# Expert numbers read into a ring of eight registers, four at a time, in place of one block load of twelve every eight tiles

## What was changed

The registers of each engine become a ring of eight, one per tile modulo 8. In every step whose slot is 3 or 7 modulo 8, after fc1 of the step has been issued (TensorE) or its bias added (VectorE), the engine reads the numbers of the next four tiles into the other half of the ring. There is no read at the head of a block any more. The last steps, 60 to 80, are written as one straight run in place of three; they still hold the same work. In all there are 20 reads of four numbers on each engine in place of 10 reads of twelve. ScalarE's steps take the new argument and do not call it, since ScalarE reads no expert numbers.

```diff
+REFILL = 4
...
-            def read(first):
-
-                if table is None:
-                    return []
-                eng.load(table_regs[eng], table[0:1, bass.ds(first, EARLIER + ROWS_RING)])
-                return table_regs[eng]
-
-            def expert(loaded, k):
-                return eng.snap(loaded[k], min_val=0, max_val=EXPERTS - 1)
-
-            def straight(first, steps):
-                loaded = read(first)
+            def refill(s, slot):
+
+                if table is not None and (not isinstance(s, int) or s + 1 < TILES) and slot % REFILL == REFILL - 1:
+                    at = (slot + 1) % ROWS_RING
+                    eng.load(table_regs[eng][at:at + REFILL], table[0:1, bass.ds(s + 1, REFILL)])
+
+            def expert(slot):
+                return eng.snap(table_regs[eng][slot % ROWS_RING], min_val=0, max_val=EXPERTS - 1)
+
+            def straight(steps):
                 for s in steps:
                     step(s, lambda k, ring: divmod(s + k, ring), lambda k: 0 <= s + k < TILES,
-                         lambda k: expert(loaded, s + k - first),
-                         lambda k: finishing(s + k))
+                         lambda k: expert(s + k), lambda k: finishing(s + k), lambda: refill(s, s))
 
             def turns(start, count):
                 with eng.Fori(0, count) as turn:
-                    loaded = read(turn * ROWS_RING + (start - EARLIER))
                     for u in range(ROWS_RING):
...
-                        step(turn * ROWS_RING + (start + u), at, lambda k: True, lambda k, u=u: expert(loaded, EARLIER + u + k),
-                             lambda k: None)
-
-            straight(0, range(-1, HEAD))
+                        step(turn * ROWS_RING + (start + u), at, lambda k: True, lambda k, u=u: expert(start + u + k),
+                             lambda k: None, lambda u=u: refill(turn * ROWS_RING + (start + u), start + u))
+
+            straight(range(-1, HEAD))
             if routed:
                 routed()
             turns(HEAD, PLAIN_TURNS)
-            for at in range(FINISH_FROM, TILES, ROWS_RING):
-                straight(at - EARLIER, range(at, TILES + 3 if at + ROWS_RING >= TILES else at + ROWS_RING))
+            straight(range(FINISH_FROM, TILES + 3))
...
-            table_regs[dve] = [dve.alloc_register(f"dve_expert{j}") for j in range(EARLIER + ROWS_RING)]
+            table_regs[dve] = [dve.alloc_register(f"dve_expert{j}") for j in range(ROWS_RING)]
...
                     dve.tensor_tensor(hb[:, ring, :], bank[ring][:, :], b1[:, bass.ds(e, 1), :].rearrange("p o f -> p (o f)"),
                                       ALU.add).then_inc(hb_ready, 1)
+                refill()
...
-            table_regs[pe] = [pe.alloc_register(f"pe_expert{j}") for j in range(EARLIER + ROWS_RING)]
+            table_regs[pe] = [pe.alloc_register(f"pe_expert{j}") for j in range(ROWS_RING)]
...
                     pe.matmul(bank[ring][:, :], xdT[:, ring, :], w1[:, bass.ds(e, 1), :].rearrange("p o f -> p (o f)"),
                               start=True, stop=True).then_inc(fc1_ps, 1)
+                refill()
```

More of the change, by code:

```diff
@@ L1044, in results, with step @@
                 copy(of_image(res, n), there[:, P:P + HW]).then_inc(res_ready, 1)
-            def step(s, at, inside, expert, finish):
+            def step(s, at, inside, expert, finish, refill):
                 ring = at(0, 2)[1]
```

## The computation

```
x = x + conv4x4(groupnorm(x));  t = to_tokens(x)
t = t + attention(layernorm(t))
t = t + ffn(layernorm(t))
def ffn(x):                                  # 4096 tokens, 8 experts, top 2
    logits = x @ router_w.T + router_b
    topk_val, topk_idx = top_k(logits, 2);  weights = softmax(topk_val)
    h1, h2 = split(x @ fc1_w[e].T + fc1_b[e])      # 128 -> 2 x 256, for each chosen expert e
    return sum(weights[e] * ((silu(h1) * h2) @ fc2_w[e].T + fc2_b[e]))
```

## Where the time went without the edit

| what | value |
|---|---|
| time, median of 3 runs | 435.21 us |
| profiled execution's own time / its span | 429.95 us / 428.0 us |
| granted TensorE clock, mean over the span | 0.927 |
| TensorE matmul busy, whole span | 350.0 us (82%) |
| VectorE busy | 300.6 us (70%) |
| GpSimd busy | 232.0 us (54%) |
| fc1 matmuls (line 1839), 156 of them | 82.5 us busy |
| register loads of line 446, each engine | 10 |

### Profiler output for the unedited kernel

The page is one execution under the profiler, slowest core; times in us unless marked ns, Lnnn a source line. Parts: engine busy times, 40 slices in busy tenths (PEclk is TensorE's granted clock), DMA queues, the critical chain, the costliest instruction groups (busy, mean ns, idle before and its releaser), DMA issues.

```text
span 428.0 us, 9222 instructions
## 1 busy us (share of the span) xinstructions
PE 350.0 (82%) x2621; PEld 244.8 (57%) x2622; DVE 300.6 (70%) x801; ACT 229.3 (54%) x606; POOL 232.0 (54%) x318
## 2 busy tenths in 40 slices
PE   0787789999999999987877339889999989999721
PEld 0686445777777667765554215556666666676410
DVE  4854647888888988878755436777777777799741
ACT  1365246677777677665664114445655555556421
POOL 4281313333334557768767733767777755545640
PEclk9999769999999999999998658999999999999855
DMA  7955686556666767665411211223322332458242
GB/s 228 276 155 172 172 196 191 164 162 188 188 192 188 201 180 213 177 211 168 129 32 51 76 56 44 81 77 87 97 85 84 115 92 74 123 150 255 84 148 80
DMA packets 60375, 60.37 MB, mean 141 GB/s; under 512 B 7624, under 2 KB 51792, under 8 KB 60336
## 3 DMA queue, kind: packets, MB, share of 16 engines
q1 hardware_dynamic: 55792, 50.55, 41.3%
q0 software_dynamic: 4544, 9.35, 6.6%
HBM read 35.96 MB, written 23.90 MB: 140 GB/s over the span
## 4 chain that ended last, share of the span: by engine, by line
PE 44%; DVE 16%; DMA 10%; POOL 9%; issue 8%; SPq 6%; ACT 4%; DVEq 2%; POOLq 0%; ACTq 0%
PE score_pair L1839 10%; POOL rows_d L758 5%; PE bank L1851 5%; PE bank L1624 5%; SPq L548 4%; DMA parts_d<-qk_parts 3%; DVE x_all L1483 3%; PE bank L1834 3%; PE bank L1631 3%; DVE neg_max L1323 3%; DMA qk_rows<-parts_d 2%; PE score_pair L1579 2%; PE bank L1682 2%; PE bank L1677 2%; PE max_pair L1598 2%
## 5 line engine op out<-in xcount | busy, mean ns | idle before, releaser
L1323 DVE TENSOR_REDUCE neg_max<-max_pair 128x4 f32<-128x1024 f32 x64 | 78.2, 1222 | 38.6 <-PE max_pair L1598 38.4
L859 POOL DMA_INDIRECT results_d<-qk_parts,y_index x78 | 81.1, 1040 | 43.0 <-issue 18.6
L1839 PE MATMUL score_pair<-w,x_all 128*128 x156 | 82.5, 611 | 0.0
L938 ACT ACTIVATE probs<-score_pair 128x1024 f32<-128x1024 f32 x64 | 65.5, 1023 | 27.6 <-PE score_pair L1584 27.2
L758 POOL DMA_INDIRECT rows_d<-ln_all,slot x64 | 64.5, 1007 | 17.7 <-issue 13.5
L1065 ACT ACTIVATE x_all<-x_all 128x256 f32<-128x256 f32 x78 | 32.5, 416 | 65.9 <-DVE x_all L1483 65.9
L1851 PEld LDWEIGHTS bank<-w,x_all 128*128 128x128 f32 x312 | 46.8, 191 | 36.1 <-issue 36.1
L1483 DVE TENSOR_TENSOR x_all<-score_pair,b 128x512 f32<-128x512 f32 x78 | 53.8, 690 | 15.0 <-PE score_pair L1839 12.9
L1851 PE MATMUL bank<-w,x_all 128*128 x312 | 47.5, 275 | 0.1
L1500 DVE TENSOR_TENSOR x_all<-x_all 128x256 f32<-128x256 f32 x78 | 33.2, 426 | 19.3 <-ACT x_all L1065 19.3
L1364 DVE TENSOR_SCALAR ln<-tok,mv,rs 128x128 f32<-128x128 f32 x64 | 30.9, 526 | 12.0 <-POOL rs L822 9.3
(11 more groups left out here) (168 smaller groups left out, 660.4 us busy)
## 6 DMA issues: line engine op xcount, KB each, us to landing
qk_rows<-parts_d SPq DMA_DIRECT2D x128, 128.0 KB
parts_d<-qk_parts SPq DMA_DIRECT2D x32, 256.0 KB
x_all<-rows_d SPq DMA_DIRECT2D x78, 64.5 KB
qk_rows<-results_d SPq DMA_DIRECT2D x16, 256.0 KB, 3.1
x_all<-in_x_dram SPq DMA_DIRECT2D x4, 512.0 KB, 6.9
parts_d<-qk_parts SPq DMA_DIRECT2D x16, 128.0 KB
b<-in_L_ffn_fc_b_dram SPq DMA_DIRECT2D x8, 256.0 KB, 5.0
out_dram<-ln_all SPq DMA_DIRECT2D x16, 128.0 KB
```

Of the source, the lines that this page charges most:

```text
L859: pool.indirect_dma_start(results_d, bass.IndirectOffsetOnAxis(ap=y_index[:, ring:ring + 1], axis=0), y_sb[:, ring, :], None).then_inc(y_o ...
L938: nc.scalar.activation(probs[:, 2 * p:2 * p + 2, :, :].rearrange("p o a t -> p (o a t)"), score_pair[:, :, :].rearrange("p o t -> p (o t)" ...
L1323: dve.tensor_reduce(neg_max[:, (r + ahead) % RING, :, :, p], max_pair[:, :, :].rearrange("p o (a j) -> p o a j", a=HALVES), AX.X, ALU.max, ...
L1839: pe.matmul(bank[ring][:, :], xdT[:, ring, :], w1[:, bass.ds(e, 1), :].rearrange("p o f -> p (o f)"), start=True, stop=True).then_inc(fc1_ ...
```

## On the chip

The edit saved 1.2% of the run time.

The changed kernel takes 428.62 us (median of 6 runs, 426.6 to 430.73), the kernel before 432.95 us (median of 6, with the three told above). The ratio is 0.9884, 95% interval 0.9846 to 0.9923: 1.16% or 5.0 us faster (the two medians are 4.3 us apart), clear of the measurement's uncertainty, and inside 2%.

The account below looks back on a forecast made before the run. TensorE was taken to set the pace, held up at block heads by VectorE's twelve-register reads. Savings of 7.0 us less about 0.7 for unhidden reads gave net 6.3, 435.2 to 428.9 us, range 425 to 434.

Parts of the forecast that it names:

- The price of a head, 1.03 us: At each block head, VectorE's twelve-register read delays gated values; three tiles take 5.94 us where 4.91 would do.
- The new reads are nearly free: Inside the steps, twenty shorter reads per engine hide behind VectorE's bias addition (0.7 us) and TensorE's fc1 matmuls (0.88 us).
- The 0.7 us set aside for reads that don't hide: Across the steps, about 0.7 us of the 7.0 us gain was expected back from new reads left uncovered.
- the rival: Each read costs 0.9 us and stops its engine: up to 18 us against 7 gained, 446 us; slower by over 2%: 0.06.
- The read ahead of step 0, 0.4 us: Before the first tile of the second part, the register read gets shorter, saving 0.4 us.
- Head 12, 0.9 us: At the block head at step 12, removing the register reads saves 0.9 us.
- Heads 52 and 60, 1.8 us: At the block heads at steps 52 and 60, removing the reads saves 1.8 us together.
- Heads 68 and 76, 1.3 us: At the block heads at steps 68 and 76, where VectorE has more to do, the saving is 1.3 us together.
- GpSimd as a brake on heads 20, 28 and 36, 0.5 us: At these block heads GpSimd, behind and coupled by a ring of eight results, takes 0.5 off about 3.1 us.
- Head 44 gives nothing net: At the block head at step 44 nothing is saved: TensorE already waits 0.92 us for rows and would only wait longer.

## Afterwards

### Why the prediction was right, and which of its terms missed

The kernel got 1.16% faster (ratio 0.9884, interval 0.9846 to 0.9923; 428.62 us), and 428.9 us had been forecast. That the two times lie 0.3 us apart is luck: the forecast took 6.3 us off 435.2 us, the median of three runs, and with three more the kernel before stands at 432.95 us. What can be compared is the step, 6.3 us forecast and 5.0 us measured. In what follows a head is named by its step, and the stretch of the tiles is the time from VectorE's first fc1 bias addition to its last.

**The main cause:** at the head of every block of eight tiles VectorE had to read twelve registers, 0.91 us, before it could add the first bias; TensorE, which otherwise ran without a gap at 1.64 us a tile, got the gated values late. The change moved the reads into the steps, where they hide. Three tiles across a head took 5.89 to 6.13 us in the loop before and 4.93 to 5.07 after, with 4.91 as TensorE's pace: about 1 us for each of the five heads 20 to 52. TensorE's own read of twelve ran beside VectorE's: it ended sooner, but with VectorE's reads alone moved into the steps a head still cost 0.5 to 0.8 us.

Point by point:

- **The price of a head, 1.03 us, and its cause: right.** Measured 0.93 to 1.20 us for each of the loop heads 20 to 52, and 0.70 us for head 60. With TensorE's reads alone moved into the steps the loop heads stayed as they were (5.89 to 6.12 us across three tiles), so VectorE's read was the one that ended last. That TensorE's read has a price of its own at these heads was not in the forecast.
- **The new reads are nearly free: right, and freer than forecast.** A read of four takes 0.35 us on VectorE. It moved the fc2 bias addition behind it by 0.19 us and the gating not at all, since VectorE waited 0.28 us for ScalarE there anyway. Five tiles with a read among them take 8.13 to 8.17 us, 8.16 before. The 0.7 us set aside for reads that don't hide weren't needed, and the rival, that a read costs 0.9 us whatever its count and stops its engine, fell. The Trainium skill, in "DMA: Bandwidth & Descriptors", section "Latency and other measured facts", gives about 600 ns as the floor of a `tensor_load`. Here the measurement decides: reads of four registers from SBUF took 329 to 352 ns on the two engines at the least and at the median, and a read of twelve 0.91 us.
- **The read ahead of step 0, 0.4 us: missed, it gave nothing.** Before, the first bias addition started 0.18 us after the end of the fc1 matmuls of tile 0 (257.92 to 258.10 us), and after, 0.15 us. VectorE's read of 1.09 us had ended at 257.85, just ahead of the end of those matmuls. So this read stood in the chain of waits with 1.09 us and was worth 0.03 us: what counts is how much earlier the next instruction could start without it, not its length.
- **Head 12, 0.9 us: right in size (0.85), by another cause than VectorE's read.** TensorE waits there until VectorE has finished the tables for the last four images and only then reads, so its read of twelve lies open: it stood idle 1.97 to 2.07 us where it read twelve registers and 0.90 or 0.91 us where it had the ring. TensorE's ring alone gave 0.55 of the 0.85 us.
- **Heads 52 and 60, 1.8 us: about right** (0.97 and 0.70). **Heads 68 and 76, 1.3 us: somewhat less** (0.36 and 0.54 to 0.83).
- **GpSimd as a brake on heads 20, 28 and 36, 0.5 us: not there in this kernel, but near.** Those heads gave 2.97 us (17.9 less 14.9 us, read over three tiles each; 3.04 in another trace), and between them the tiles kept 1.63 us. GpSimd was behind with its scatters of the results (the one of tile 30 started 13.7 to 14.0 us after that tile's bias addition, 12.2 before), and in the traces of the changed kernel not by enough for the ring of eight result places to stop the others. With the padding writes issued earlier as well it was: ScalarE waited 1.74 us for a place of that ring, and the tiles there took 0.9 us more. So the mechanism was rightly seen, and its place and size weren't.
- **Head 44 gives nothing net: right in kind, too mild in size.** It gave 1.20 us, and the wait for the rows of tile 48 took that back and more: TensorE's idle time there went from 0.92 us to 3.22, 2.40 and 2.02 us in three traces. The chain to those rows (eight padding writes, then the loads) starts from the bias addition of tile 40 and takes about as long as before (12.25 us before, and 13.35, 12.53 and 12.15 us in three traces of the changed kernel), so tiles computed faster behind tile 40 only wait longer. In two of three traces of the changed kernel TensorE's clock also fell to its lower level in or just behind that wait, and the two tiles took 8.38, 5.89 and 7.10 us against 4.40 before. With the padding writes issued earlier the wait vanished in both kernels, and the stretch of the tiles was 139.46 us without the change and 132.67 us with it: 6.8 us apart, in place of the 4.0, 6.3 and 5.1 us of the three traces with the wait.

So the sum, 6.3 us forecast and 5.0 measured, came out near for partly compensating reasons: 0.7 us of cost and 0.5 us of coupling that weren't there, against 0.4 us that the first read didn't give and 0.3 to 2.8 us that the wait took beyond what head 44 had given.

The forecast named VectorE's read alone as the brake, and that proved half of the matter. With VectorE's reads alone moved into the steps, a loop head still cost 0.5 to 0.8 us: TensorE's own read of twelve, with the loop's jump, left it 0.20 to 0.51 us without work, and its first matmuls behind the wait took longer. Leaving the two tiles of the wait out, the stretch of the tiles took 136.34 us before, 128.32 with both moved, 135.60 with VectorE's alone and 135.33 with TensorE's alone. In the trace with VectorE's alone the tiles at head 12 took 2.1 us more than before, with the clock fallen; without that it would be about 133.5 us, an estimate that takes head 12 as it was before. So the parts give about 2.8 and 1.0 us, and both together 8.0: the two reads ran side by side, and removing one uncovers the other. These parts rest on one trace each. Their whole times, with ratios of 0.9899 and 0.9951 and intervals that reach 1.0002, don't tell either of them from the kernel before.

### What to carry to other kernels

A blocking register read at a loop's head costs each engine that makes it, and those costs run side by side: take it away on every engine, or the next one turns up. Put it right behind an instruction that runs for longer than the read, ahead of a place where the engine waits anyway, and read only as many registers as the cover allows. A read that stands behind a wait for its own table has no cover at all. When tiles get faster ahead of a gate that has its own chain (here writes and loads of 10 us), read how long that chain is first: what is saved between its start and the gate is given back in full, and an idle TensorE can lose clock on top. Faster engines also run into a slower one beside them sooner: here a ring of eight results was about to fill up.

### What the runs showed of the hardware that had not been expected

- A register read from SBUF goes by the register: 0.35 us for four and 0.91 us for twelve on VectorE, 0.34 and 0.91 us on TensorE.
- The sequencer runs a read while the engine still computes: with 0.69 us of bias addition ahead of it, 0.35 us of reading delayed the next operation by 0.19 us only.
- TensorE's clock fell from its upper to its lower level (2.4 to 1.2 GHz) behind short waits, but not reliably: after 3.22, 2.02 and 2.07 us without matmuls fc1 of a following tile took 1.91 us in place of 1.02 (granted clock 0.69 over 5 us in the first of these, 0.66 in the other two), and after 2.40, 1.99 and 1.97 us it did not. The tiles behind a wait with the fall took 1.6 to 2.1 us more than those behind one without. The Trainium skill, in "TensorE: Matmul & The Clock Gate", section "Part 1: The HAM clock gate", says that the throttled clock is the default and that activity releases it; these falls behind a wait, and the return once matmuls ran on, agree with that.
